# Short bf16 fill products in TensorE's waits, ahead of the wait for the bank, with a new order on every engine

## The diff under test

The fills become bf16 products of 256 columns on a constant tile `still`, which GpSimd sets as its first instruction. They go to the bank that was given out longest ago (an unused one while there is one) and are issued after the wait for that bank's last reader, but before the wait for the step's own bank. Their number goes from 14 to 123: 45 ahead of `mod_mm.0`, 35 ahead of `b_mean2.0`, the rest in groups of 1 to 7 up to unit 1. `between` puts one more product of that kind ahead of each narrow product of `mod_mm`, `gate_mm` and `b1_mm`, 18 in all. The order of the steps is new on all four engines, with some steps on another engine than before. No step of the computation is left out or added.

```diff
 ORDER = {
     "tensor": """
-        mod_mm.0@0+6 b_T0.0@0+2 outer_mm.0@1 b_x.0@2 b_z.0@3 b_T0.1@4 b_dtmm.0@2 b_z.1@1 b_x.1@5 gate_mm.0@2
-        b_dtmm.1@5 b_T0.2@1 b_mean1.0@3 b_var1.0@5 b_z.2@2 b_x.2@0 b_mean2.0@3+1 b_var2.0@2+1 b_dtmm.2@0
-        b_mean1.1@4+1 b_T0.3@2 b1_mm.0@3 b_var1.1@0 q_proj0.0@5 q_proj1.0@3 b_mean1.2@0 b_mean2.1@1 b_x.3@7
-        b_var1.2@2 b_var2.1@5 b1_mm.1@2 v_proj1.0@5 b_dtmm.3@7 b_z.3@1 q_proj1.1@6+3 b_mean2.2@1 q_proj0.1@3
...
+        mod_mm.0@0+45 b_T0.0@1+2 outer_mm.0@2 b_T0.1@0 b_x.0@3 b_z.0@4 b_x.1@5 b_dtmm.0@3 b_dtmm.1@5+1 b_T0.2@3
+        b_z.1@2 gate_mm.0@6 b_x.2@5 b_mean1.0@2 b_var1.0@4+4 b_mean2.0@2+35 b_dtmm.2@1 b_var2.0@4 b_mean1.1@6
+        b_z.2@0 b_var1.1@4 b1_mm.0@2+5 q_proj0.0@0 q_proj1.0@4 b_mean2.1@6 b_T0.3@3 b_var2.1@2+1 v_proj1.0@7
+        b_mean1.2@2 b_x.3@3 b_z.3@0 b_dtmm.3@3+6 b1_mm.1@6 b_var1.2@0+3 v_proj0.0@3 q_proj1.1@5 q_proj0.1@3
+        b_mean2.2@2+7 b_mean1.3@0 b_var2.2@1+3 kT_mm0.0@7+3 qT_mm0.0@1 b_var1.3@7 kT_mm1.0@1 qT_mm1.0@2 s_mm1.0@1+4
+        s_mm0.0@5 q_proj0.2@3 v_proj1.1@7 qT_mm1.1@0+4 q_proj1.2@1 b_mean2.3@5 pT_mm11.0@6 kT_mm0.1@3 qT_mm0.1@4
...
     "scalar": """
-        table_gelu.0 half_tanh.0 table_exp.0 b_ln0.0 b_rstd0.0 b_h.0 b_ln0.1 b_rstd0.1 b_ln0.2 b_rstd0.2
-        table_gelu.0 b_tanh.0 b_dt.0 b_decay.0 b_gate.0 b_gate.1 b_tanh.1 b_dt.1 table_exp.0 b_ln0.3 b_sq1.0
-        b_rstd0.3 b_h.2 b_xs.0 b_ln1.0 b_rstd1.0 table_gelu.0 b_decay.1 b_tanh.2 b_gate.2 b_sq2.0 table_exp.0
-        b_ln2.0 b_xs.1 b_rstd2.0 table_gelu.0 b_dt.2 b_sq1.1 b_decay.2 table_exp.0 b_ln1.1 b_rstd1.1 wq_hi.1
...
+        table_gelu.0 half_tanh.0 table_exp.0 b_ln0.0 b_rstd0.0 b_ln0.1 b_rstd0.1 b_ln0.2 b_rstd0.2 table_gelu.0
+        b_tanh.0 b_tanh.1 b_dt.0 b_decay.0 b_h.2 b_gate.0 b_dt.1 b_decay.1 b_gate.1 b_sq1.0 b_tanh.2 table_exp.0
+        b_ln1.0 b_xs.0 b_rstd1.0 b_ln0.3 wq_hi.0 b_sq2.0 b_rstd0.3 b_xs.1 b_ln2.0 b_sq1.1 b_rstd2.0 table_gelu.0
+        b_dt.2 b_gate.2 b_decay.2 table_exp.0 b_ln1.1 b_xs.2 b_rstd1.1 qk_sq0.0 w1_hi.0 b_sq2.1 qk_sq1.0 b_ln2.1
...
@@ banks()
+        unused = [b for b in range(8) if b not in last]
+        idle_bank[name, int(unit)] = (unused[0], None) if unused else (next(iter(last)), last[next(iter(last))])
         mine = [int(bank) + k for k in range(2 if name in TWO_BANKS else 1)]
...
-        last.update({b: (name, int(unit)) for b in mine})
-    return bank_of, before, idle_products
+        for b in mine:
+            last.pop(b, None)
+            last[b] = (name, int(unit))
+    return bank_of, before, idle_products, idle_bank
...
+        still = sb("still", [128, L], BF16)
...
             def take_bank(name, u):
+                if idle_products[name, u]:
+                    bank, owner = idle_bank[name, u]
+                    pe.wait_ge(sig["still_set"], 1)
+                    if owner:
+                        pe.wait_ge(sig[FREED_BY[owner[0]]], owner[1] + 1)
+                    for _ in range(idle_products[name, u]):
+                        mm(ps[:, bank, 0:L], still[:, 0:D], still[:], start=True, stop=True)
                 for owner, unit in before[name, u]:
                     pe.wait_ge(sig[FREED_BY[owner]], unit + 1)
-                if idle_products[name, u]:
-                    pe.wait_ge(sig["consts_set"], 1)
-                for _ in range(idle_products[name, u]):
-                    mm(ps[:, bank_of[name, u], 0:D], avg[:], avg[:], start=True, stop=True)
+
+            def between(name, u):
+                mm(ps[:, bank_of[name, u], L:2 * L], still[:, 0:D], still[:], start=True, stop=True)
...
             def mod_mm(u, name, vectors):
                 take_bank(name, 0)
                 pe.wait_ge(sig["silu_set"], 1)
+                pe.wait_ge(sig["still_set"], 1)
...
                 for k, j in enumerate(vectors):
+                    between(name, 0)
                     last = mm(full(name, 0)[:, SEQS * k:SEQS * (k + 1)], ...
...
             def bias_product(l):
...
+                        between("b1_mm", l)
                         last = mm(ps[0:m, bank_of["b1_mm", l], 3 * half + k:3 * half + k + 1], ...
...
         @block.gpsimd
+            g.memset(still[:], 0.0625).then_inc(sig["still_set"], 1)
```

More of the change, by code:

```diff
@@ L56 @@
     "tensor": """
-        mod_mm.0@0+6 b_T0.0@0+2 outer_mm.0@1 b_x.0@2 b_z.0@3 b_T0.1@4 b_dtmm.0@2 b_z.1@1 b_x.1@5 gate_mm.0@2
-        b_dtmm.1@5 b_T0.2@1 b_mean1.0@3 b_var1.0@5 b_z.2@2 b_x.2@0 b_mean2.0@3+1 b_var2.0@2+1 b_dtmm.2@0
-        b_mean1.1@4+1 b_T0.3@2 b1_mm.0@3 b_var1.1@0 q_proj0.0@5 q_proj1.0@3 b_mean1.2@0 b_mean2.1@1 b_x.3@7
-        b_var1.2@2 b_var2.1@5 b1_mm.1@2 v_proj1.0@5 b_dtmm.3@7 b_z.3@1 q_proj1.1@6+3 b_mean2.2@1 q_proj0.1@3
-        b_mean1.3@5 b_var2.2@2 b_var1.3@0 qT_mm1.0@0 v_proj0.0@2 kT_mm0.0@6 kT_mm1.0@0 qT_mm0.0@1 s_mm1.0@6
@@ L62 @@
[L62 to L81, removed]
-    "scalar": """
-        table_gelu.0 half_tanh.0 table_exp.0 b_ln0.0 b_rstd0.0 b_h.0 b_ln0.1 b_rstd0.1 b_ln0.2 b_rstd0.2
-        table_gelu.0 b_tanh.0 b_dt.0 b_decay.0 b_gate.0 b_gate.1 b_tanh.1 b_dt.1 table_exp.0 b_ln0.3 b_sq1.0
-        b_rstd0.3 b_h.2 b_xs.0 b_ln1.0 b_rstd1.0 table_gelu.0 b_decay.1 b_tanh.2 b_gate.2 b_sq2.0 table_exp.0
-        b_ln2.0 b_xs.1 b_rstd2.0 table_gelu.0 b_dt.2 b_sq1.1 b_decay.2 table_exp.0 b_ln1.1 b_rstd1.1 wq_hi.1
[L87 to L105, removed]
@@ L106 @@
-    "vector": """
[L107 to L123, removed]
-        c_act0.2 kT1.4 v_sb1.4 c_na.3 c_z.3 c_nb.3 qk_clip0.5 qk_na1.5 c_xn.3 qk_nb1.5 x_ffn.2 c_lo.3 rot_u0.5
-        rot_w0.5 c_act1.3 s_max0.4 c_act0.3 c_act2.3 qk_nc1.5 qk_na0.5 qk_nb0.5 qk_nc0.5 s_max1.4 qk_ss1.6
-        rot_u1.6 s_rec0.4 qk_clip1.6 q_unit0.5 x_ffn.3 s_norm0.4 s_rec1.4 v_sb1.5 rot_w1.6 qk_ss0.6 rot_u0.6
-        rot_w0.6 qk_clip0.6 qk_na1.6 s_max0.5 qT1.5 qk_nb1.6 qk_na0.6 qk_nb0.6 qk_nc1.6 qk_nc0.6 oT0.4 s_max1.5
-        s_rec0.5 rot_u0.7 x_attn.4 qk_ss0.7 rot_w0.7 s_rec1.5 qk_clip0.7 rot_u1.7 rot_w1.7 c_z.4 qT0.6 qk_ss1.7
-        qk_na0.7 qk_nb0.7 qk_clip1.7 rot1.7 qk_nc0.7 s_max0.6 qk_na1.7 k_unit0.7 qk_nb1.7 oT1.5 qk_nc1.7 c_na.4
-        s_max1.6 kT0.7 s_rec0.6 qT1.7 v_sb1.7 s_max0.7 pT01.6 s_rec1.6 c_nb.4 c_xn.4 x_attn.5 s_norm1.6 c_hi.4
-        s_max1.7 s_rec0.7 pT11.6 oT1.6 s_rec1.7 s_norm1.7 c_na.5 c_z.5 x_attn.6 pT00.7 c_nb.5 c_act0.4 c_xn.5
-        c_act1.4 c_hi.5 c_act2.4 oT1.7 c_z.6 x_attn.7 c_na.6 c_act0.5 c_nb.6 c_act1.5 c_xn.6 c_hi.6 c_act2.5
-        x_ffn.4 o_comp.0 c_na.7 c_z.7 c_nb.7 x_ffn.5 c_xn.7 c_hi.7 c_lo.7 o_comp.1 c_act2.6 c_act1.6 c_act0.6
-        c_act1.7 c_act2.7 c_act0.7 x_ffn.6 o_comp.2 x_ffn.7 o_comp.3""",
@@ L135 @@
-    "gpsimd": """
-        b_xh.0 b_xh.1 rot_set.0 b_xh.2 rot0.0 rot1.0 q_unit1.0 k_unit0.0 k_unit1.0 q_unit0.0 rot1.1 b_xh.3
-        h_lo.2 rot0.1 s_norm1.0 k_unit0.1 q_unit0.1 k_unit1.1 q_unit1.1 s_norm0.0 rot1.2 k_unit1.2 s_norm1.1
-        q_unit1.2 k_unit0.2 rot_set.1 rot1.3 q_unit1.3 k_unit1.3 q_unit0.3 c_lo.0 s_norm0.2 wq_lo.1 s_norm1.3
-        s_norm0.3 c_lo.1 rot1.4 c_lo.2 k_unit1.4 q_unit1.4 k_unit0.4 q_unit0.4 rot1.5 h_lo.6 rot0.5 k_unit0.5
-        k_unit1.5 q_unit1.5 s_norm1.4 rot1.6 h_lo.7 rot0.6 k_unit1.6 q_unit1.6 q_unit0.6 s_norm0.5 k_unit0.6
-        s_norm1.5 rot0.7 q_unit0.7 q_unit1.7 k_unit1.7 s_norm0.6 c_lo.4 s_norm0.7 c_lo.5 c_lo.6""",
+        mod_mm.0@0+45 b_T0.0@1+2 outer_mm.0@2 b_T0.1@0 b_x.0@3 b_z.0@4 b_x.1@5 b_dtmm.0@3 b_dtmm.1@5+1 b_T0.2@3
@@ new lines @@
+        pT_mm10.0@7 b_var2.3@6 s_mm0.1@3 oT_mm1.0@7 kT_mm1.1@1 pT_mm01.0@2 pT_mm00.0@5 s_mm1.1@0 oT_mm0.0@5
+        v_proj0.1@2 v_proj0.2@3 q_proj1.3@4 v_proj1.2@6 q_proj0.3@0 qT_mm1.2@2 kT_mm1.2@6 wo_mm.0@7 kT_mm0.2@2
+        pT_mm01.1@3 pT_mm10.1@4 pT_mm11.1@5 pT_mm00.1@6 c_mean.0@7 s_mm1.2@2 c_var.0@4 qT_mm0.2@6 oT_mm1.1@0
+        oT_mm0.1@1 s_mm0.2@6 wo_mm.1@1 kT_mm0.3@2 v_proj1.3@3 qT_mm0.3@1 c_mean.1@0 c_up0.0@4 c_var.1@6
+        c_up2.0@7 kT_mm1.3@3 qT_mm1.3@1 pT_mm11.2@2 c_up1.0@5 v_proj0.3@0 pT_mm10.2@1 s_mm0.3@2 pT_mm01.2@4
@@ new lines @@
+        pT_mm00.2@1 s_mm1.3@6 c_down.0@5 oT_mm1.2@0 c_up1.1@5 c_up0.1@4 q_proj1.4@2 c_up2.1@0 oT_mm0.2@1
+        q_proj0.4@6 wo_mm.2@1 pT_mm10.3@2 pT_mm11.3@4 c_mean.2@1 pT_mm01.3@5 pT_mm00.3@0 c_var.2@4 c_down.1@3
+        oT_mm1.3@2 oT_mm0.3@3 v_proj0.4@0 q_proj1.5@1 q_proj0.5@4 c_up0.2@6 c_up1.2@3 wo_mm.3@7 c_up2.2@1
+        c_mean.3@7 qT_mm0.4@3 kT_mm0.4@6 c_var.3@0 v_proj1.4@2 c_down.2@1 v_proj0.5@0 s_mm0.4@6 qT_mm1.4@2
+        kT_mm1.4@1 c_up1.3@3 q_proj1.6@4 c_up0.3@0 c_up2.3@1 s_mm1.4@2 c_down.3@1 kT_mm1.5@0 qT_mm0.5@1
@@ new lines @@
+        q_proj0.6@6 v_proj1.5@0 kT_mm0.5@4 pT_mm01.4@5 qT_mm1.5@2 pT_mm00.4@3 s_mm0.5@4 pT_mm11.4@2 pT_mm10.4@3
+        q_proj0.7@0 s_mm1.5@2 oT_mm1.4@6 oT_mm0.4@7 q_proj1.7@4 wo_mm.4@7 qT_mm1.6@6 qT_mm0.6@2 v_proj1.6@3
+        pT_mm00.5@7 c_mean.4@2 kT_mm0.6@6 v_proj0.6@0 pT_mm01.5@3 c_var.4@6 pT_mm10.5@7 s_mm0.6@0 pT_mm11.5@7
+        kT_mm1.6@4 oT_mm0.5@3 s_mm1.6@4 oT_mm1.5@3 kT_mm0.7@2 v_proj1.7@7 qT_mm0.7@3 kT_mm1.7@0 v_proj0.7@1
```

(29 more changed lines are left out.)

42 lines of the change are left out of this document (39 added, 3 removed).

## The program it belongs to

```python
mod = (silu(c) @ wmod).reshape(32, 6, 1, 128)          # sa, ca, ga, sb, cb, gb
h = layernorm(x) * (1 + ca) + sa
x = x + ga * scan_layer(h, ...)     # tanh(x_in), sigmoid(z), h_t = a_t h + (1 - a_t) x_t, layernorm, + input
h = layernorm(x) * (1 + cb) + sb
for l in range(2):                  # inside: the transformer's two layers
    qkv = shift_token(h) @ wqkv[l]
    q, k = rotary_xpos(l2norm(q) * qs, l2norm(k) * ks)
    h = h + local_attention(q, k, v) @ wo[l]
    f = layernorm(shift_token(h)) * lg + lb
    a, g = split(f @ w1[l] + b1[l]);  h = h + (a * gelu(g)) @ w2[l] + b2[l]
x = x + gb * h
```

## Where the time went without the edit

| | before |
|---|---|
| median of 3 runs | 213.05 us (212.37 to 213.28) |
| profiled execution | 213.35 us |
| its span, slowest core (core 2) | 211.2 us |
| spans of the 8 cores | 208.0 to 211.2 us |
| mean granted TensorE clock by core | 0.959 to 0.983 |
| TensorE (PE) busy | 192.6 us, 91% |
| VectorE (DVE) busy | 178.6 us, 85% |
| ScalarE (ACT) busy | 177.2 us, 84% |
| GpSimd (POOL) busy | 96.8 us, 46% |
| chain that ended last | PE 70%, ACT 15%, DVE 6% |

### One profiled run, no edit

One profiled execution on the slowest core, in us unless ns is written; L12 is line 12 of the kernel. 1 busy time (PEld: TensorE's weight loads), 2 busy tenths in 40 slices (PEclk: granted clock), 3 DMA queues, 4 the chain that ended last, 5 costly groups with the idle time before them and its releaser, 6 DMA issues.

```text
span 211.2 us, 5525 instructions; the slowest of 8 cores (208.0 to 211.2 us)
## 1 busy us (share of the span) xinstructions
PE 192.6 (91%) x1890; PEld 149.9 (71%) x1890; DVE 178.6 (85%) x394; ACT 177.2 (84%) x513; POOL 96.8 (46%) x81
## 2 busy tenths in 40 slices
...
DMA packets 4908, 8.36 MB, mean 40 GB/s; under 512 B 1041, under 2 KB 2706, under 8 KB 4882
## 3 DMA queue, kind: packets, MB, share of 16 engines
...
HBM read 5.40 MB, written 0.52 MB: 28 GB/s over the span
## 4 chain that ended last, share of the span: by engine, by line
PE 70%; ACT 15%; DVE 6%; issue 4%; DMA 2%; DVEq 0%; SPq 0%; ACTq 0%
PE ps L545 7%; PE ps L510 7%; PE ps L469 5%; PE ps L501 5%; ACT prob L742 4%; PE ps L594 4%; PE ps L526 4%; PE ps L447 4%; PE ps L448 3%; PE ps L569 3%; PE ps L449 3%; PE ps L570 2%; PE ps L571 2%; PE ps L558 2%; DMA x_row<-in_x 2%
## 5 line engine op out<-in xcount | busy, mean ns | idle before, releaser
L742 ACT ACTIVATE prob<-ps,nmax 128x128 f32<-128x128 f32 x128 | 45.1, 406 | 2.1 <-DVE nmax L1068 2.1
L1271 POOL TENSOR_TENSOR qk_u<-qk_u,rn 128x512 f32<-128x512 f32 x28 | 29.6, 1080 | 16.5 <-DVE rn L1054 16.5
L1263 POOL TENSOR_TENSOR qk_u<-qk_u,qk_w 128x1024 f32<-128x1024 f32 x12 | 29.1, 2424 | 5.6 <-DVE qk_w L1106 5.6
L742 ACT ACTIVATION_READ_ACCUMULATOR prob<-ps,nmax 128x1 f32 x128 | 31.3, 247 | 0.0
L1275 POOL TENSOR_TENSOR prob<-prob,lrec 128x1024 f32<-128x1024 f32 x11 | 21.3, 1941 | 13.8 <-DVE lrec L1075 13.8
L1094 DVE TENSOR_TENSOR qk_u<-ps,rot 128x1024 f32<-128x1024 f32 x16 | 19.5, 1216 | 2.1 <-ACT qk_sq L688 1.9
L1068 DVE TENSOR_REDUCE nmax<-ps 128x8 f32<-128x1024 f32 x16 | 19.4, 1219 | 1.7 <-PE ps L501 1.6
L1106 DVE TENSOR_TENSOR qk_w<-ps,rot 128x512 f32<-128x512 f32 x32 | 20.4, 679 | 0.0
L469 PE MATMUL ps<-idf,qk_u 128*128 128x128 f32 x128 | 18.0, 276 | 2.3 <-DVE qk_w L1106 1.8
L1036 DVE TENSOR_REDUCE ss<-qk_sq 128x16 f32<-128x1024 f32 x16 | 19.3, 1208 | 0.0
L510 PE MATMUL ps<-idf,prob 128*128 128x128 f32 x128 | 18.1, 278 | 1.1 <-ACT prob L742 1.1
...
## 6 DMA issues: line engine op xcount, KB each, us to landing
...
w2s<-in_w SPq DMA_DIRECT2D x1, 384.0 KB, 11.1
```

Of the source, the lines that this page charges most:

```text
L742: last = f(prob[:, t, h, :], ps[:, bank_of[f"s_mm{t}", u] + h // 4, o], ACT.Exp, bias=nmax[:, t, h:h + 1], accum_out=lsum[:, t, h:h + 1])
L1263: g.tensor_tensor(qk_u[:, u % 2, t, :], qk_u[:, u % 2, t, :], qk_w[:, t, :], ALU.add).then_inc(sig[f"rot{t}"], 1)
L1271: g.tensor_tensor(x, x, r, ALU.mult).then_inc(sig[f"{'qk'[which]}_unit{t}"], 1)
```

## A guess before measuring

TensorE, full from 66 us on, was taken as the bound, so gains had to come ahead of it: 213.05 - 5.5 + 1 = 208.5 us, then 208 for steps pulled forward; range 203.5 to 212.3 us.

## Measured

New time over old: 0.9887, so faster.

The changed kernel takes 210.25 us (median; before 212.76 us in the same comparison). The ratio is 0.9887, 95% interval 0.9859 to 0.9915: faster by 1.1%, 2.4 us. The profiled execution took 210.15 us; its slowest core is again core 2, with a span of 208.1 us instead of 211.2 us.

The account below looks back on a forecast made before the run.

Parts of the forecast that it names:

- The clock: Early TensorE products run slow although full clock is recorded; the short bf16 fills were to hold the fast level.
- What the clock is worth: Faster TensorE products ahead of 66 us: 2.0 us gained between 7 and 18.8 us, 1.5 from 40 to 47.
- The table loads: ScalarE, nearly full: the new order merges early groups, one pair of loads fewer, 2 x 1.28 us, taken as 2.0.
- The fills' own cost: TensorE: fills at 0.11 us fast, 0.21 slow, 14 us in all; first 45 delay the first transposes about 1 us.
- The reordered middle: The new order of steps in the middle of the kernel: counted as neutral, with no gain or loss.
- the work from 66 us on: TensorE busy 57.9 of the next 58 us at full clock, no step shorter; gain only by starting it earlier.
- The strongest way to the other side: Start: fast level late, fills at 0.21 us, mod_mm near 11 us, transposes 4 us late; 217 us, slower 0.13.

## Afterwards

### Why the prediction was right in direction and wrong about the place

**The main cause.** The kernel became 1.1% faster because the new order is 2.9 us shorter behind the first out-projection (79 us), where no fill stands and the clock was already full: 125.5 us from there to the last feed-forward products in the old order, 122.6 us in the new one, on every core, with or without fills. Of this, 2.1 us are waits of TensorE that are gone (idle 3.4 us before, 1.3 us after; the longest one, 1.6 us, was a product waiting for a bank that VectorE freed late), and 0.8 us is work moved ahead of that point. Which of the moved steps or banks took the other waits away was not tested. The fills give no net gain; they pay for the head of the new order. With the new order and no fill the kernel took 1.0% longer than before, the first out-projection starting at 83.1 us; with them it starts at 78.8 us, where the old order with its 14 fills had 79.0 us (each on its slowest core). So the measured gain needs both parts: 2.9 us from the tail, and fills that undo what the new head loses without them, 4.1 us against these 79.0 us. How much of that loss is the order's, and how much comes from dropping the 14 old fills too, stays open: without any fill the granted clock was 0.72 to 0.81 from 18.8 to 47 us, and the old order was not run so.

**The time and the direction.** Forecast were 208 us and faster with a chance of 0.74; measured were 210.25 us, inside the range and on the likeliest side, with about half of the forecast gain (2.4 of 5 us).

**The clock.** The prediction read slow products where the record grants 1.00, and expected the fills to mend that. They did: the 256-column pair fell from 1.06 to 0.70 us, and the granted clock from 40 to 47 us rose from 0.52 to 1.00. The Trainium skill says, on the page TensorE: Matmul & The Clock Gate (section Seeing it yourself), that the recorded clock events can be unreliable and should be cross-checked; the trace of before agrees, with 1.00 recorded over pairs of 1.06 us.

**What the clock is worth: a term that the slowest core did not get.** 3.5 us were taken for it (2.0 before 18.8 us, 1.5 from 40 to 47 us), as if a clock once held stayed up. Instead it fell again behind the last fill: in the changed kernel five of eight cores, the slowest among them, have a granted clock of 0.81 from 57 to 66 us, where the slowest core had 1.00 before. The fall stands behind a wait of 1.9 us that all eight have. From its end to the first out-projection these five take 17.9 to 18.0 us and the other three 16.4 us. The same two values, 16.4 and 18.0 to 18.1 us, come back without the 45 first fills and with GpSimd's residual put first, 24 core traces in all. So this fall costs 1.6 us, about as much as was forecast for the clock from 40 to 47 us. No run put fills into that wait. That the forecast's 1.5 us for that stretch were of the right size is shown by the old order with all 123 fills: from 36 us to the first out-projection the four cores that kept the clock from 40 to 47 us took 1.5 us less than the four that lost it. With 63 fills in the waits of the old order the clock was not held on every core either. The time was that of before (ratio 0.998 with an interval that holds 1), and the slowest core had 0.86 from 18.8 to 31 us and 0.82 from 57 to 66 us; the two cores that kept 1.00 started the first out-projection at 74.3 and 75.3 us, against 75.8 to 79.0 us before. So the clock was worth its price on the cores that kept it, and in both orders the slowest core, which sets the time, was not among them.

In the first 20 us the 45 fills bring nothing in sum: without them the first 256-column pair took 1.13 us, and the time was 210.09 us. A wait there that is not TensorE's is in the trace. GpSimd stood behind the load of the rotation tables until 19.1 us, and the residual that TensorE needed started at 21.1 us, as it did before the change. With the residual put first it started at 19.3 us, and the first out-projection 1.5 us earlier.

**The table loads.** One pair fewer was counted as 2.0 us of the gain. ScalarE's busy time from 18.8 to 31 us fell from 11.6 to 10.1 us, but the first out-projection came only 0.2 us earlier. No run took this part alone, so its share stays open.

**The fills' own cost.** Forecast was that the 45 first fills end near 8 us and delay the first transposes by about 1 us. They end at 8.9 us, and the transposes start at 9.40 instead of 8.21 us; without these fills the time is the same, so what they cost and what they bring cancel, or neither reaches the end. In the old order the same fills hold up more, since there VectorE reads the modulation before it normalises the first rows: with all 123 fills put into the old order the first transposes started at 10.35 us, and the kernel took 215.36 us.

**The step that failed.** "The reordered middle I count as neutral." It is where the gain lies. That gave the work from 66 us on no term. The prediction argued that TensorE is full there and that no step gets shorter, and read 57.9 of 58 us up to 124 us as if it held to the end. So the time fell into the range with its gain in another place than forecast, which is in part luck. Behind 124 us there were 3.3 us of idle TensorE in the trace of before (32.7 busy of the 36 us to 160 us), within the reach of a new order.

**The strongest way to the other side.** Slower because the fast level comes late and the fills run at half speed: it happened in part. The 45 fills took 7.75 us, 0.17 us each, between the 0.11 us that the 35 later ones took (3.98 us) and the 0.21 us of that case. The narrow products behind them started at 8.7 us, not near 11 us, and the kernel without these fills was no faster.
